# A four-layer graph network: x W1 inside the edge counting, inverse degrees on rows and sums, and four recurrence steps in a loop body

## What was changed

x W1 is computed inside the loop over the windows: two of its four products stand ahead of each window, one row tile for two windows, in twelve tiles of which two are done twice. A constant column in the one-hot matrix of the sources gives the degrees as one more row of the counts, which ten small products turn into columns. The count matrix stays unscaled; instead the rows of h1 and h2 are scaled by the inverse root of the degree as ScalarE copies them, and the sums by VectorE as they leave PSUM, with bias and ReLU by ScalarE behind it. The transposed copy is scaled as it is stored. Counts go to memory in five pieces by columns while the counting runs. The recurrence loop's body holds four steps in place of two, on all engines, with the last two of the 1250 steps behind the loop; the steps themselves are moved into functions unchanged (GpSimd's is shown).

```diff
 COPIES = 16
+STEPS = 4
...
         e_int = hn_f[:, 750:1250].bitcast(I32).rearrange("p (a h e) -> p a h e", a=2, h=2)
-        e_col = hn_f[:, 1250:1250 + 3 * ET].rearrange("p (a t) -> p a t", a=3)
         e_src, e_dst, e_w = e_col[:, 0], e_col[:, 1], e_col[:, 2]
-        w_part = hn_f[:, 1730:2370].rearrange("p (t a) -> p t a", a=4)
...
 
...
 
-            sp.wait_ge(s("win_counts"), NW)
-            for h in range(2):
-                half = slice(5 * h, 5 * h + 5)
-                sp.dma_start(tiles(d_cnt[half]), adj_v[0:NP, half]).then_inc(s(f"cnt_out{h}"), 16)
+            for q in range(NW // 5):
+                sp.wait_ge(s("win_counts"), 5 * q + 5)
+                columns = slice(5 * q * WD, (5 * q + 5) * WD)
+                sp.dma_start(tiles(d_cnt)[:, :, columns], adj_v[0:NP, :, columns]).then_inc(s(f"cnt_out{5 * q // (NW - 5)}"), 16)
...
+            pool.memset(src_hot[:, :, N:N + 1], 1.0).then_inc(s("const"), 1)
+            pool.memset(src_hot[:, :, N + 1:HOT], 0.0).then_inc(s("const"), 1)
...
-            with pool.Fori(0, N // 2) as i:
-                for u in range(2):
-                    t = 2 * i + u
-                    for c in range(2):
-                        pool.wait_ge(s(f"gru_high{c}"), t + 2)
-                        pool.wait_ge(s(f"gru_upd{c}"), t + 1)
-                        new, start = (a.rearrange("p (j a) -> p j a", a=4) for a in (upd[:, 1 - u, c], upd_add[:, c]))
-                        pool.tensor_tensor(start[:, :, 1:3], new[:, :, 2:3].broadcast_to([P, 2, 2]), signs[:].rearrange("p (j a) -> p j a", a=2), ALU.mult).then_inc(s(f"gru_fresh{c}"), 1)
-                        pool.tensor_copy(r1[:, 2 * c:2 * c + 2, bass.ds(t, 1)], upd[:, 1 - u, c, 2:8:4]).then_inc(s(f"gru_kept{c}"), 1)
+            def gru_step(t, u):
+
+                for c in range(2):
+                    pool.wait_ge(s(f"gru_high{c}"), t + 2)
+                    pool.wait_ge(s(f"gru_upd{c}"), t + 1)
+                    new, start = (a.rearrange("p (j a) -> p j a", a=4) for a in (upd[:, 1 - u, c], upd_add[:, c]))
+                    pool.tensor_tensor(start[:, :, 1:3], new[:, :, 2:3].broadcast_to([P, 2, 2]), signs[:].rearrange("p (j a) -> p j a", a=2), ALU.mult).then_inc(s(f"gru_fresh{c}"), 1)
+                    pool.tensor_copy(r1[:, 2 * c:2 * c + 2, bass.ds(t, 1)], upd[:, 1 - u, c, 2:8:4]).then_inc(s(f"gru_kept{c}"), 1)
+
+            with pool.Fori(0, N // STEPS) as i:
+                for step in range(STEPS):
+                    gru_step(STEPS * i + step, step % 2)
+            for t in range(N // STEPS * STEPS, N):
+                gru_step(t, t % 2)
...
-            def agg_cols(name, bank0, rows, mat):
+            def agg_cols(name, bank0, rows, mat, read="stored", first=None):
 
                 i = 0
                 for f in range(KT):
                     for n0, n1 in NCH:
-                        o = out_rows(i, bank0, None, f"{name}_stored")
+                        o = out_rows(i, bank0, None, f"{name}_{read}")
                         for t in range(NT):
+                            if first and i == 0:
+                                first(t)
                             m = mm(o[:, 0:n1 - n0], rows[0:NP, t, f * P:(f + 1) * P], mat[0:NP, t, n0:n1],
                                    start=(t == 0), stop=(t == NT - 1))
                         m.then_inc(s(f"{name}_done"), 1)
...
+                if u == 0:
+                    pe.wait_ge(s("x_staged"), i + 1)
+                    pe.wait_ge(s("h1_stored"), i + 1)
+                for k in range(2 * u, 2 * u + 2):
+                    m = mm(psum[0:NP, 4], x_stage[:, k], wslot(0)[:, k], start=(k == 0), stop=(k == KT - 1), skip_group_check=True)
+                if u == 1:
+                    m.then_inc(s("h1_done"), 1)
+
             def window(w, u):
 
                 blocks = pe.value_load(bounds[0:1, 1, bass.ds(w, 1)], min_val=1, max_val=EH)
...
-            with pe.Fori(0, NW // 2) as i:
+            pe.wait_ge(s("w1_in"), 16)
+            with pe.Fori(0, H1) as i:
                 for u in range(2):
+                    h1_half(i, u)
                     window(2 * i + u, u)
-            for w in range(NW // 2 * 2, NW):
+            for w in range(2 * H1, NW):
                 window(w, w % 2)
 
             pe.wait_ge(s("win_counts"), NW)
-            for c, (n0, n1) in enumerate(NCH):
+            for t in range(NT):
+                m = mm(psum[0:NP, 7, t:t + 1], adj_v[:, NT - 1, t * NP:(t + 1) * NP], ident[:, NP:NP + 1], start=True, stop=True, skip_group_check=True)
+            m.then_inc(s("deg"), 1)
+            pe.wait_ge(s("win_read"), NW + 2)
+            pe.wait_ge(s("h1_stored"), H1 + 1)
+            for b, (name, column) in enumerate((("invdeg_col_ready", invdeg_col), ("inv_col_ready", inv_col))):
+                pe.wait_ge(s(name), 1)
                 for t in range(NT):
-                    m = mm(psum[:, 4 + c, 0:n1 - n0], ones[0:NP], adj_v[0:NP, t, n0:n1], start=(t == 0), stop=(t == NT - 1))
-                m.then_inc(s("deg"), 1)
-            pe.wait_ge(s("xcols_in"), 16)
-            pe.wait_ge(s("w1_in"), 16)
-
-            pe.wait_ge(s("win_read"), NW + 2)
-
-            pe.wait_ge(s("deg1"), 3)
-            for t in range(NT):
-                m = mm(psum[0:NP, 7, t:t + 1], inv_row[0:1, t * NP:(t + 1) * NP], ones[0:1, 0:1], start=True, stop=True, skip_group_check=True)
-            m.then_inc(s("deg1_turn"), 1)
-
-            def inv_everywhere(h1_tile):
-
-                if h1_tile == 2:
-                    pe.wait_ge(s("inv_col_ready"), 1)
-                    for t in range(NT):
-                        m = mm(psum[:, 4 + t // 4, (t % 4) * NP:(t % 4 + 1) * NP], inv_col[0:NP, t:t + 1].to_broadcast([NP, P]), ident[0:NP, 0:NP],
-                               start=True, stop=True, skip_group_check=True)
-                    m.then_inc(s("inv_rows"), 1)
-
-            rows_product("h1", 0, r1, wslot(0), before=inv_everywhere)
-            pe.wait_ge(s("h1_stored"), NT)
-            pe.wait_ge(s("norm"), NT)
-            agg_cols("conv1", 4, hn, adj_v)
-
+                    m = mm(psum[:, 4 - 4 * b + t // 4, (t % 4) * NP:(t % 4 + 1) * NP], column[0:NP, t:t + 1].to_broadcast([NP, P]), ident[0:NP, 0:NP],
+                           start=True, stop=True, skip_group_check=True)
+                m.then_inc(s("inv_rows"), 1)
+
+            pe.wait_ge(s("invdeg_ready"), 1)
+            agg_cols("conv1", 4, hn, adj_v, "scaled", first=lambda t: (pe.wait_ge(s("h1_scaled"), t + 1), pe.wait_ge(s("loops"), t + 1)))
+
+            pe.wait_ge(s("inv_rows_read"), 1)
...
-            agg_cols("conv2", 0, hn, adj_v)
+            agg_cols("conv2", 0, hn, adj_v, "scaled")
...
-            with pe.Fori(0, N // 2) as i:
-                for u in range(2):
-                    t = 2 * i + u
...
+            with pe.Fori(0, N // STEPS) as i:
+                for step in range(STEPS):
+                    gru_step(STEPS * i + step, step % 2)
+            for t in range(N // STEPS * STEPS, N):
+                gru_step(t, t % 2)
...
-            def take_rows(name, bank0, base=0):
+            def take_rows(name, bank0, base=0, scale=None):
 
                 for t in range(NT):
                     act.wait_ge(s(f"{name}_done"), base + t + 1)
-                    nc.scalar.copy(hn[0:NP, t], psum[0:NP, bank0 + t % 4]).then_inc(s(f"{name}_stored"), 1)
+                    if scale is None:
+                        m = nc.scalar.copy(hn[0:NP, t], psum[0:NP, bank0 + t % 4])
+                    else:
+                        m = nc.scalar.activation(hn[0:NP, t], psum[0:NP, bank0 + t % 4], ACT.Copy, scale=scale[0:NP, t:t + 1])
+                    m.then_inc(s(f"{name}_stored"), 1)
+
+            def shift_cols(name, dst, bias):
+
+                i = 0
+                for f in range(KT):
+                    for n0, n1 in NCH:
+                        act.wait_ge(s(f"{name}_scaled"), i + 1)
+                        nc.scalar.activation(dst[:, f, n0:n1], dst[:, f, n0:n1], ACT.Relu, bias=bias[:, f:f + 1]).then_inc(s(f"{name}_stored"), 1)
+                        i += 1
...
+            act.sem_inc(s("h1_stored"), 1)
...
-            with act.Fori(0, NW // 2) as i:
-                for u in range(2):
-                    take_window(2 * i + u, u)
-            for w in range(NW // 2 * 2, NW):
+
+            def stage(i):
+
+                nc.scalar.copy(x_stage, r1[:, :, bass.ds(i * NT // H1 * NP, NP)]).then_inc(s("x_staged"), 1)
+
+            act.wait_ge(s("xcols_in"), 16)
+            stage(0)
+            with act.Fori(0, H1) as i:
+                take_window(2 * i, 0)
+                act.wait_ge(s("h1_done"), i + 1)
+                nc.scalar.copy(hn[0:NP, bass.ds(i * NT // H1, 1)].rearrange("p t n -> p (t n)"), psum[0:NP, 4]).then_inc(s("h1_stored"), 1)
+                stage((i + 1) % H1)
+                take_window(2 * i + 1, 1)
+            for w in range(2 * H1, NW):
                 take_window(w, w % 2)
```

(205 more changed lines are left out.)

## What the kernel has to compute

```python
N, E, D = 1250, 20000, 512                     # nodes, edges sorted by dst, width
x = layernorm(x + gcn_gru(x))                  # layer 0
#   conv(h) = segment_sum((h W)[src] * inv[src] * inv[dst], dst) + (h W) * inv^2 + b, inv = rsqrt(degree + 1)
#   h = relu(conv(relu(conv(x, W1, b1)), W2, b2))
#   1250 GRU steps in sequence over the rows of h:
#     r = sigmoid(pi_r + ph_r); z = sigmoid(pi_z + ph_z); n = tanh(pi_n + r * ph_n); h = (1 - z) * n + z * h
#   out = (all states) @ W_fc + b_fc
x = layernorm(x + gcn_batchnorm(x))            # layer 1
x = layernorm(x + sage_experts(x))             # layer 2: 4 experts, 2 layers each, top 2 by gate; uses 1/degree
x = layernorm(x + relu(weighted_sum(x @ W)))   # layer 3: edge weights
```

## Baseline

| | |
|---|---|
| three runs | 5028.41, 5030.59 and 5030.91 us, median 5030.59 us |
| the profiled execution | 5028.03 us, span 5025.8 us |
| TensorE products, weight loads, VectorE, ScalarE, GpSimd busy | 97%, 84%, 57%, 39%, 17% |
| recurrence products on the chain that ended last | 63% of the span |
| counting windows, x W1, aggregations on that chain | 3%, part of 4%, part of 5% |

### One profiled run, no edit

One profiled execution on the slowest core, in us unless ns is written; L12 is line 12 of the kernel. 1 busy time (PEld: TensorE's weight loads), 2 busy tenths in 40 slices (PEclk: granted clock), 3 DMA queues, 4 the chain that ended last, 5 costly groups with the idle time before them and its releaser, 6 DMA issues.

```text
span 5025.8 us, 335766 instructions
## 1 busy us (share of the span) xinstructions
PE 4893.7 (97%) x131794; PEld 4218.9 (84%) x131795; DVE 2881.4 (57%) x16350; ACT 1950.6 (39%) x15372; POOL 841.4 (17%) x5071
## 2 busy tenths in 40 slices
PE   7889999999999999999999999999999999999989
PEld 7765569999999999999999999999999445555554
DVE  6551346666666666666666666666666625445551
ACT  0110025555555555555555555555555001122110
POOL 0000002222222222222222222222222000000000
PEclk9999999999999999999999999999999999999989
DMA  1011210000000000000000000000000100011011
GB/s 62 0 67 67 99 49 0 0 0 0 0 0 0 0 0 0 0 0 0 0 0 0 0 0 0 0 0 0 0 0 0 60 17 20 18 36 37 25 50 41
DMA packets 28932, 81.11 MB, mean 16 GB/s; under 512 B 1594, under 2 KB 1834, under 8 KB 28858
## 3 DMA queue, kind: packets, MB, share of 16 engines
q1 hardware_dynamic: 28858, 80.03, 4.3%
HBM read 58.08 MB, written 21.95 MB: 16 GB/s over the span
## 4 chain that ended last, share of the span: by engine, by line
PE 94%; DVE 2%; issue 2%; DVEq 1%; ACT 0%; POOL 0%; DMA 0%; ACTq 0%; SPq 0%; POOLq 0%
PE psum L495 63%; PE psum L567 8%; PE psum L363 5%; PE psum L353 4%; PE psum L579 4%; PE psum L411 3%; PE psum L476 2%; PE psum L553 2%; PE psum L643 2%; DVE r L880 1%; PE psum L426 0%; PE psum L458 0%; DVEq L875 0%; DVE r L879 0%; DVE stat L813 0%
## 5 line engine op out<-in xcount | busy, mean ns | idle before, releaser
L495 PE MATMUL psum<-h,r 128*128 128x16 f16 (+1 forms) x80000 | 3008.5, 181 | 9.6 <-ACT psum L707 4.5
L495 PEld LDWEIGHTS psum<-h,r 128*128 128x128 f16 x80000 | 2639.5, 96 | 11.0 <-DVEq L993 5.2
L495 PE MATMUL psum<-h,hn 128*128 128x16 f16 (+1 forms) x40000 | 2124.3, 177 | 0.0
L495 PEld LDWEIGHTS psum<-h,hn 128*128 128x128 f16 x40000 | 1591.5, 96 | 0.0
L999 DVE TENSOR_TENSOR_SCAN psum<-mul_rz,psum 128x6 f32<-128x6 f32 x5000 | 854.3, 171 | 536.7 <-PE psum L495 488.1
L707 ACT COPY psum<-big 128x2 f32 (+1 forms) x7506 | 1003.3, 163 | 0.0
L315 POOL TENSOR_TENSOR upd_add<-upd,signs 128x4 f32<-128x4 f32 x2500 | 499.3, 200 | 2542.0 <-DVE upd L1018 1779.2
L720 ACT ACTIVATE mul_n<-psum 128x2 f32<-128x2 f32 x2500 | 433.7, 173 | 1123.2 <-DVE psum L999 1123.1
L1018 DVE TENSOR_TENSOR_SCAN upd<-upd_mul,upd_add 128x8 f32<-128x8 f32 x2500 | 418.1, 167 | 300.4 <-ACT upd_mul L725 300.4
L729 ACT ACTIVATE upd_add<-psum 128x2 f32<-128x2 f32 x2500 | 433.1, 173 | 297.5 <-DVE psum L1005 297.5
L1014 DVE TENSOR_TENSOR_SCAN h<-upd_mul,upd_add 128x8 f16<-128x8 f32 x2500 | 425.8, 170 | 169.2 <-POOL upd_add L315 4.4
(11 more groups left out here) (224 smaller groups left out, 2532.7 us busy)
## 6 DMA issues: line engine op xcount, KB each, us to landing
ws<-in_Wl SPq DMA_DIRECT2D x9, 1024.0 KB, 5.4
ws<-in_Wr SPq DMA_DIRECT2D x9, 1024.0 KB, 7.6
edge_counts<-adj SPq DMA_DIRECT2D x2, 3051.8 KB
edge_weights<-big SPq DMA_DIRECT2D x1, 6103.5 KB
adj_rows<-big SPq DMA_DIRECT2D x1, 6103.5 KB
adj<-adj_rows SPq DMA_DIRECT2D x1, 6103.5 KB
big<-edge_counts SPq DMA_DIRECT2D x1, 6103.5 KB
adj<-edge_weights SPq DMA_DIRECT2D x1, 6103.5 KB
```

What stands on the lines that cost most here:

```text
L495: m = mm(places, whh16[g][:, part, 2 * kc + k, (2 * c + j) * P:(2 * c + j + 1) * P], state.unsqueeze(1).broadcast_to([P, COPIES, 2 - part] ...
```

## A guess before measuring

TensorE was taken to bound the kernel nearly throughout. The terms, 5030.6 - 41 (counting and the stretch behind it) + 3 (evictions, transposes) - 2 (recurrence), gave near 4990 us; the forecast was 4989 us, between 4970 and 5009.

## Measured

Run time went down by 1.3%.

The changed kernel takes 4969.51 us (median of four runs, 4962.0 to 4972.71) against 5030.75 us (median of four runs, 5028.41 to 5036.87): a ratio of 0.9874, 95% interval 0.9857 to 0.9891, 61.2 us less. The prediction was 4989 us between 4970 and 5009. The direction was right; the time lies half a microsecond under the range, less than the interval leaves open (the ratio's interval is 4959 to 4976 us).

What follows compares the result with a forecast made beforehand.

Steps and rivals of the forecast that it cites:

- The stretch behind the counting: From the counting's end to the first aggregation: 63.5 us shrink to 8 to 10 us, saving about 54 us.
- The counting: Loop over windows: x W1's 41 us mostly fill 36.8 us idle; 10 us left, plus 3 us waiting for W1.
- The hiding: In the counting: most of TensorE's 36.8 us idle ahead of 50 opening products filled by x W1, 10 us left.
- The wait for W1: In the counting: the loop now waits for W1 to land, costing 3 us.
- Later stages of the convolutions: Aggregations stay 84 us; evictions by two engines in turn and scaled transposes cost 3 us.
- The recurrence: Recurrence loop: 313 fewer back edges give 3 to 6 us, longer first pass and tail take 3 back; net minus 2.
- The way to the other side: Recurrence loop: doubled body leaves TensorE's instruction store, 311 back edges pay 4.14 us each, about 6280 us; chance of slower 0.05.

## Afterwards

### Why the time came out below the prediction

The main cause of the 61.2 us is TensorE's own path: x W1 left the stretch between the counting and the first aggregation and went into idle time that TensorE had at every window of the counting, where it cost less than nothing, because TensorE's clock no longer fell there. With x W1 put back behind the counting, and with it the copies and the scaling that ScalarE does for it, all else kept, the kernel took 5011.03 us, 41.5 us more than the changed kernel's 4969.51. The remaining part before the first aggregation, 17.3 us, is the cheaper way to the degrees and their inverses: ten one-column products in place of 21.3 us of column sums, and scales on rows and sums in place of a pass over the count matrix.

The steps of the prediction, one by one:

- The stretch behind the counting. Predicted to shrink from 63.5 to 8 to 10 us, and 54 us gained; measured 10.6 us and 52.9. Right in the main, and for the reasons given; it was 0.6 us above the estimate, and the clock accounts for more than that: it was granted at 0.50 for the first set of inverse rows, which took 4.24 us, and at 1.00 for the second, the same products, which took 2.40.
- The counting. This is the step that failed. It was to end about 13 us later: most of x W1's 41 us hidden in 36.8 us of idle time at the windows' starts, 10 us left over, and 3 us of waiting for W1; the clock stood in it at nothing, without a reason. It ended 6.3 us sooner. That is a difference of 19.3 us, and the miss of the point prediction, 4989 to 4969.5 us, is 19.5 us; the other terms missed by about 1 us each, up and down, and the terms added up to 4990.6 us and not to 4989.
  - The granted clock was left out, and it is the larger part, 11.0 of the 19.3 us. In the counting it was 0.95 before, and as low as 0.86 and 0.87 in 25 us slices; the same slices were 1.00 after, and the counting's own, one-hot products, whose number did not change, went from 240.2 to 229.2 us of busy time, 11.0 us less. TensorE's clock has two levels, 1.2 and 2.4 GHz. In the kernel before it fell to the lower one nine times in the counting, each time just behind a wait of 1.1 to 1.6 us at a window's start, for 30.7 us in all, and there TensorE got through 40 one-hot products in 2 us in place of some 60. A third of 30.7 us, about 10 us, is thus an estimate of what the clock cost before, in keeping with the 11.0 us. After, it fell once, in the last window, the only one without x W1 ahead of it. The Trainium skill, "TensorE: Matmul & The Clock Gate", section "A second HAM failure mode: psum-queue depth-cycling", tells of short idle times between groups of products that make the clock go back and forth between its levels in another kernel; the trace agrees, with 0.86 to 1.00 from slice to slice before and 0.99 over the counting once the idle time was filled.
  - The hiding was sized too small, though the idle time was read too large: 5.2 of the 36.8 us came once, ahead of the first window, and 31.6 us at the windows' starts. Four records of x W1 take 1.82 to 1.95 us on the chain, and without them TensorE passed about as long between a window's last product and the next window's first one-hot product (in one case the closing products start at 295.17 us and the next one-hot products at 296.94). The idle time booked to the opening products fell from 31.6 to 1.1 us, and all of TensorE's idle time in the counting from 46.81 to 13.65 us, 33.2 us less. TensorE's busy time rose by 26.8 us; without the 11.0 us that the one-hot products became shorter it would have risen by 37.8, and the counting would have ended some 5 us later, an estimate, where 13 were predicted. The opening products now follow x W1 at once; TensorE's reading of the next window's bounds, which stands behind x W1 in the code, must run while x W1 does, which is argued from the code.
  - Both were shown without the change: products whose sums nobody read, put ahead of the windows of the kernel before, made its counting 6.9 us shorter, at a clock of 0.99 in place of 0.95, with one fall in the last window, which had no such products, in place of nine. Its idle time fell by 34.1 us (46.81 to 12.76) and its one-hot products took 10.1 us less (240.2 to 230.1), so without the faster clock it would have ended some 3 us later, again an estimate. Twice as many products cost 40.75 us more, 1.70 us a window, at the same 0.99. So the idle time had room for about what the change put there, and the clock gave back the rest.
  - The wait for W1 did not come about. The first x W1 products started at 15.15 us, released by VectorE's plan of the windows and not by a transfer; they took 3.64 us, twice their later length, and the first one-hot products still started at 18.68 us against 18.53 before, since VectorE's first matrices had been the later ones anyway.
- Later stages of the convolutions. Predicted to lose 3 us by evictions on two engines in turn and by scaled transposes; measured 2.1 us (59.25 us of lead at the first aggregation, 57.14 at the recurrence). The transposes went from 14.31 to 15.89 us. Right.
- The recurrence. Predicted to gain 2 us net, by fewer back edges; it took 3195.6 us in place of 3198.6, 3.0 us less, and the reason was wrong, so that the size came out near is luck. With two steps in the body again, all else as changed, it took 3195.0 us. The 2.54 and 2.56 us that had been read as a step inside the body and one across the back edge have nothing to do with the back edge: in the changed kernel they stand side by side within one body, and the mean step is 2.550 us with two steps a body or four. In the kernel before 77 of the 1239 steps behind the first ten (by the starts of TensorE's products over the whole loop) took about 2.60 us (mean of all 2.552), in the changed kernel none did; 1239 times the difference of the two means is the 3.0 us. Why those steps were longer was not found.
- The way to the other side, a loop body that no longer stays in TensorE's instruction store, so that every pass pays 4.14 us, did not come about: with four steps a body TensorE had a granted clock of 1.00 and no idle time in any stretch of the recurrence past its first steps. The 4.14 us that had been taken for the first back edge's price are none: the changed kernel waits 4.97 us at the same place, after the second step, which is now the middle of its first body (first line below).
- The layers after the recurrence, which the change does not touch, took 1129.2 us before, 1134.2 in the profiled run after, 1125.2 in the run with two steps, and 1136.2 in the one with unused products. The code is the same in all four, so these 11 us are no effect of the edits made to them; four executions of the changed kernel alone lie 10.7 us apart, but whether it differs by execution or by kernel was not measured. The profiled run after, at 4972.71 us, was the slowest of four, and that before, at 5028.03, lay 2.7 us under its median, which is why the stretches add up to 55.0 us of gain and not to 61.2.

The period of the recurrence, from TensorE's timeline of the changed kernel (start us, duration us; the wait in the first body, then one group of every step):

```profile
651.95 0.29 PE L508 MATMUL psum<-h,r 128*128 128x16 f16 x4 [4.97 <-DVE h L1072]
...
2802.95 0.26 PE L508 MATMUL psum<-h,hn 128*128 128x32 f16 x4
...
2805.50 0.26 PE L508 MATMUL psum<-h,hn 128*128 128x32 f16 x4
...
2808.06 0.26 PE L508 MATMUL psum<-h,hn 128*128 128x32 f16 x4
...
2810.60 0.26 PE L508 MATMUL psum<-h,hn 128*128 128x32 f16 x4
...
2813.16 0.26 PE L508 MATMUL psum<-h,hn 128*128 128x32 f16 x4
```

With four steps a body just one of these four intervals, 2.55, 2.56, 2.54 and 2.56 us, crosses a back edge.

### What to carry to other kernels

Before work is moved into an engine's idle time, measure that time from the last instruction ahead of it to the first behind it, and compare it with the whole length of the work: here waits of 1.1 to 1.6 us, 1.6 to 1.8 us from product to product, took 1.82 to 1.95 us of products each, which by an estimate cost some 3 to 5 us in 24 windows together, and as many again cost 1.70 us a window. Leave out what comes once, such as the 5.2 us ahead of the first window here. Look at the granted clock of the stretch as well, in slices of a few microseconds; where it was 0.50 behind short waits, filling them brought 1.00, the work around them took 10 to 11 us less, and the work moved in cost less than nothing. A difference of a hundredth of a microsecond between two rows rounded to a hundredth is no term for a sum; count over some hundred steps instead.

### What the runs showed of the hardware that was not expected

Products that nobody needs can shorten a stretch: some 45 us of them (24 times 1.82 to 1.95 us) took 6.9 us off the counting of the kernel before, where the granted clock had fallen to 0.50 just behind nine of the waits of 1.1 to 1.6 us at the windows' starts. With these waits filled it fell but once, in the one window that had no products ahead of it.

The same recurrence code ran at different speeds in kernels that differ only ahead of it. It took 3198.6 us in the kernel before, 3210.8 with unused products ahead of 24 windows, and 3194.2 with twice as many (731.84 to 3926.01 us). In the slow one every fourth step is 0.06 us longer (310 of the 1239 steps behind the first ten take 2.59 us or more), in the stretch below with the delay at the first products of a step. Its timeline on TensorE (start us, duration us; one group of every step, and the long one):

```profile
2002.08 0.26 PE L499 MATMUL psum<-h,hn 128*128 128x32 f16 x4
...
2004.20 0.33 PE L499 MATMUL psum<-h,hn 128*128 128x16 f16 x4
...
2004.70 0.26 PE L499 MATMUL psum<-h,hn 128*128 128x32 f16 x4
...
2007.25 0.26 PE L499 MATMUL psum<-h,hn 128*128 128x32 f16 x4
...
2009.80 0.26 PE L499 MATMUL psum<-h,hn 128*128 128x32 f16 x4
```

The intervals are 2.62, 2.55 and 2.55 us. The granted clock is 1.00 over each of these recurrences, so it is not that. The kernel before has 77 such steps of 1239, of 2.60 us on average, which is why its recurrence takes 3 us longer than the changed kernel's; the changed kernel, with two steps or four, has none, and neither has the one with twice as many unused products. What makes the difference, the place of the code or the engines' position to each other, was not found; one profiled run stands for each kernel.
